# q kept in SBUF and copied from there, and VectorE alone merging the heads, in a fused attention and feed-forward kernel

## Chip, cores, metric

One Trainium2 chip; the program runs on one core. The metric is the time of the program on the device in microseconds, the median of several runs. Lower is better.

## What is computed

`x` is [2, 4096, 256]: 8192 tokens in two batches. Two residual blocks follow each other, each with a layernorm ahead of it and one behind it. The first is a linear attention (16 heads of 16) whose key sums run over all 4096 tokens of a batch, the second three layers with weights of +1 and -1.

```python
q = relu(LN(x) @ Wq.T + bq); k = relu(LN(x) @ Wk.T + bk); v = LN(x) @ Wv.T + bv   # 16 heads of 16
q_ = concat([q * sin, q * cos]); k_ = concat([k * sin, k * cos])                   # by position
kv = einsum('nld,nlm->ndm', k_, v)                                                 # over the whole batch
z  = 1 / maximum(einsum('nld,nd->nl', q_, k_.sum(1)), 1e-4)
x  = x + LN((einsum('nld,ndm->nlm', q_, kv) * z) @ Wo.T + bo)
h  = relu(s0 * concat([LN(x), -LN(x)]) @ K0) * 2                                   # K: +1 or -1
h  = relu(s1 * h @ K1) * 2
x  = x + LN(s2 * h @ K2)
```

## The kernel before, in words

The tokens are cut into 16 chunks of 512 (`NCH = 16`, 8 per batch, `NB = 8`). Each chunk is 4 tiles of 128 tokens (`T = 4`). Every matrix operand is split into a high and a low part, so a product is two or three passes (`passes`, L415 for nearly all products). Every engine has a program of its own, written out by hand in the order in which it runs, and semaphores tie them together. TensorE is PE, VectorE DVE, ScalarE ACT, GpSimd POOL; SP issues all DMAs but the last add to `out`.

Three stages follow each other:

- **The first 8 chunks** (0 to about 122 us, `project` on each engine): load x into the one buffer `xa` (SP `load_x`), its statistics (DVE L1049), the norm (ACT L792), 8 transposes (PE L433), the split (`split_x`), products for k, v (banks ffp, yp) and q (bank wp), q's relu (ACT `keep_q`, L809), and the sums of k times v (PE L470). PE's transposes of the next chunk wait for `keep_q`, since both use the banks wp. DVE turns weights of the feed-forward into f16 beside it (`w0_half_part`, `w1_part`, `w2_whole`).
- **The step to attention** (122 to some 210 us), written out without a loop: attention of chunks 0 to 2, k and v of chunks 8 to 10 and the first feed-forward pass.
- **Loops.** `both(f)` (5 passes, f = 1 to 5, about 58.3 us each) does feed-forward of chunk f, attention of f + 2 and q, k, v of f + 10; `ff_at(f)` (46.7 us each) does the rest without q, k, v.

q's way: attention needs each head's q twice, once times sin and once times cos, on partitions of its own. `keep_q` writes `q_st`, SP's `store_q` writes it twice to the DRAM tensor `q_rows`, and `load_rows(c)` reads it back as `q_dup` [128, 2, 2, 512], even and odd heads apart. POOL (`q_even`, L1520) and DVE (`q_odd`, L1159) multiply it by positions (`pos_rows`) into `qsc`. `q_dup` and `pos_rows` are single buffers, so `load_rows(c)` waits for both products of chunk c - 1:

```python
def load_rows(c):
    src = pick(rows_d, c)
    after(sp, s_qs, c * KE)
    after(sp, s_qc, c * KE)
    sp.dma_start(pos_rows[:], src).then_inc(s_rows, 16)
```

`attend(c)` (PE L499) leaves four banks: even heads in yp, odd heads in a pair of banks called `odd` (wp, acc or ffp). Some of their rows hold denominators. DVE's `merge(c)` takes the odd banks: `den` is a running maximum over masked banks (L1174, L1166), and `att` is the odd bank times a mask plus `num_e` (L1178). `num_e` is the even bank times a mask, made by ACT's `keep_even` (L814). `even_den` then takes the denominators of the even banks. `invert` is a reciprocal of `den` (L1187), `spread` and `quotients` make `att`, `split_att` (ACT L839, DVE L1202) its two parts, and PE's `project_o` the output product.

Semaphores that matter: `s_nm` counts `att` of `merge` (PE waits for it before it writes wp again), `s_ne` counts `num_e`, `s_den` the steps of `den` (before `layer2` writes yp again), `s_atp` attends, `s_qs` and `s_qc` the two products of q. `add_x` (POOL L1527) adds the loaded x (`x1n`, SP `load_xr`) to the normed attention; `store_x1` writes x1n out before the next `load_xr`. `idle_products(n)` are products of zeros without a use in the result.

Of the kernel before, what the change touches and what calls it, by code (L numbers as in the profile page):

```python
# [87 lines left out]
def build(nc, x, wq_t, wkv_t, wo_t, bq, bkv, bo, k0, k1, k2, scales, rows_d, cols_d, ident_d, mask_d, out):  # L88
    ctx = ExitStack()
    with ctx:  # L90
# [32 lines left out]
        q_st = sb("q_st", [P, KE, CH])  # L123
# [15 lines left out]
        qsc = (sb("qsc0", [P, 2, KE, CH]), sb("qsc1", [P, 2, KE, CH]))  # L139
        att = sb("att", [P, KE, CH])  # L140
        num_e = sb("num_e", [P, KE, CH])
        den = sb("den", [P, CH])
        rec = sb("rec", [P, KE, CH])
# [5 lines left out]
        q_rows = nc.dram_tensor("q_rows", [NCH, 2 * P, KE * CH], F32, kind="Internal").ap()  # L149
        raw = qsc[0][:].rearrange("p s h c -> p (s h) c")  # L150
# [5 lines left out]
        h2_lo = sb("h2_lo", [P, KF, CH], F16)  # L156
        fo = sb("fo", [P, T, E])
# [60 lines left out]
        s_x0 = (sem("x0_low_loaded"), sem("x0_high_loaded"))  # L218
        s_xa = sem("xa_loaded")
# [32 lines left out]
        s_qst = sem("q_stored")  # L252
# [6 lines left out]
        s_ne = sem("num_even_kept")  # L259
# [46 lines left out]

        FIRST_LOADS, SCALE_LOADS, LATE_LOADS = 4, 4, 5
# [4 lines left out]
        def _(sp):  # L312
            def load_x(a):
                src = pick(x_c, a)
                sp.wait_ge(s_xn, a * T)
                sp.dma_start(xa[:].rearrange("p t e -> p (t e)"), src).then_inc(s_xa, 16)

            def load_rows(c):
# [33 lines left out]
            sp.dma_start(x_1[:].rearrange("p t e -> p (t e)"), x_c[1]).then_inc(s_xa, 16)  # L352
# [26 lines left out]
            load_x(NB + 2)
            store_q(NB)  # L380
            store_x1(0)
            load_xr(1)
            store_q(NB + 1)
            load_rows(3)
            load_x(NB + 3)
            store_q(NB + 2)
            with sp.Fori(1, NB - 3) as f:
                load_x(f + (NB + 3))
                load_rows(f + 3)
                store_x1(f)  # L390
# [22 lines left out]
        def _(pe):  # L413
# [220 lines left out]
            idle_products(12, ffp[0])  # L634
# [24 lines left out]
            pe.wait_ge(s_den, 2 * G)  # L659
# [23 lines left out]
            pe.wait_ge(s_den, 3 * G)  # L683
# [9 lines left out]
            def both(f, last):  # L693
# [29 lines left out]
                pe.wait_ge(s_den, c * G + 2 * G)  # L723
# [13 lines left out]
            def ff_at(f, attention=True):  # L737
# [22 lines left out]
                if attention:  # L760
                    pe.wait_ge(s_den, c * G + 2 * G)
# [20 lines left out]
        def _(act):  # L782
# [851 lines left out]
```

## Time and profile before

| | |
|---|---|
| median of 3 runs | 977.24 us (976.89 to 977.67) |
| the profiled execution | 979.44 us, of which its span is 977.8 |
| PE busy | 937.5 us, 96% |
| VectorE, ScalarE, GpSimd busy | 645.4, 440.7, 100.5 us |
| mean granted clock of PE | 0.984 of full |
| moved by DMA | 74.65 MB, 76 GB/s on average |

The profile is of one execution. In the rows below, L12 is line 12 of the kernel before; a group is written out<-in by the program's names, and q_st, q_dup, num_e and so on are the tiles named above. "idle before <- releaser" is the time that the engine stood still, and what ended it. The granted clock (PEclk) is in parts of full speed (2.4 GHz), and its lower level of 0.50 is 1.2 GHz. Lengths of SP's rows are the time to issue, not to land.

### The profile page before, as it was taken

How to read it: one execution, taken by the hardware profiler on the slowest of the kernel's cores; microseconds unless marked ns; L12 is line 12 of the kernel's file. 1: busy time of each engine (PE TensorE's matmuls, PEld its weight loads, DVE VectorE, ACT ScalarE, POOL GpSimd, SP SyncE). 2: the span in 40 equal slices, each digit the busy share in tenths (PEclk: the TensorE clock that was granted, in tenths of full speed). 3: DMA queues.
4: the chain of work that ended last, by engine and by line, in shares of the span. 5: the costliest groups of instructions: out<-in, count | busy, mean ns of one | idle time of the engine just before them, and what ended most of it. 6: DMA issues, size and time to landing. Idle time of an engine off the chain costs nothing.

```text
span 977.8 us, 17531 instructions
## 1 busy us (share of the span) xinstructions
PE 937.5 (96%) x6389; PEld 557.2 (57%) x6389; DVE 645.4 (66%) x1508; ACT 440.7 (45%) x876; POOL 100.5 (10%) x126
## 2 busy tenths in 40 slices
PE   9586998999999999999999999999999999999997
PEld 6465765575565656556564555555556464655544
DVE  7385789856675866767667676767585858575333
ACT  5374755554545444545434343444443434344232
POOL 0101011202002020110202020202020202011000
PEclk9888999999999999999999999999999999999999
DMA  7444442133050321403223122121213041111010
GB/s 242 138 141 140 141 144 94 70 93 93 1 161 23 109 73 37 145 0 116 45 80 84 74 45 75 43 97 21 97 21 106 12 118 43 21 43 22 1 22 22
DMA packets 25445, 74.65 MB, mean 76 GB/s; under 512 B 3904, under 2 KB 6720, under 8 KB 25408
## 3 DMA queue, kind: packets, MB, share of 16 engines
q1 hardware_dynamic: 23248, 66.30, 20.5%
q0 software_dynamic: 2160, 7.87, 5.1%
q8 instruction: 22, 0.36, 0.2%
q14 instruction: 15, 0.12, 0.0%
HBM read 41.13 MB, written 33.03 MB: 76 GB/s over the span
## 4 chain that ended last, share of the span: by engine, by line
PE 85%; DMA 5%; DVE 4%; ACT 4%; issue 1%; POOL 0%; SPq 0%; ACTq 0%; DVEq 0%; POOLq 0%
PE ffp L415 36%; PE wp L415 17%; PE acc L415 15%; PE yp L415 12%; DMA xa<-x 4%; PE acc L470 2%; PE wp L519 1%; PE wp L433 1%; ACT ob L792 1%; PE yp L499 1%; DMA q_rows<-q_st 1%; DVE ln_a_stats L1049 1%; ACT xn L792 1%; DVE att L1178 1%; ACT q_st L809 1%
## 5 line engine op out<-in xcount | busy, mean ns | idle before, releaser
L415 PE MATMUL ffp<-h_hi,w 128*128 128x512 f16 x704 | 267.3, 380 | 0.0
L415 PE MATMUL ffp<-h_lo,w 128*128 128x512 f16 x704 | 266.8, 379 | 0.0
L1044 DVE SCALAR_TENSOR_TENSOR h_lo<-ffp,h_hi 128x512 f16<-128x512 f32 x152 | 104.0, 688 | 145.6 <-ACT h_hi L849 145.4
L849 ACT ACTIVATE h_hi<-ffp 128x512 f16<-128x512 f32 x152 | 90.2, 593 | 170.5 <-PE ffp L415 170.4
L415 PE MATMUL acc<-h_hi,w 128*128 128x512 f16 x320 | 121.4, 379 | 0.0
L415 PE MATMUL acc<-h_lo,w 128*128 128x512 f16 x320 | 121.3, 379 | 0.0
L415 PEld LDWEIGHTS ffp<-h_hi,w 128*128 128x128 f16 x704 | 68.8, 98 | 88.9 <-issue 11.2
L415 PEld LDWEIGHTS ffp<-h_lo,w 128*128 128x128 f16 x704 | 69.0, 98 | 77.2
L415 PE MATMUL yp<-w,h_hi 128*128 128x256 f16 x496 | 110.4, 273 | 0.0
L415 PE MATMUL yp<-w,h_lo 128*128 128x256 f16 x496 | 110.2, 272 | 0.0
L1533 POOL DMA_DIRECT2D out<-fo x15 | 13.4, 892 | 562.6 <-ACT fo L855 526.4
L833 ACT ACTIVATE v_f<-kv,pos_cols 128x264 f32<-128x264 f32 x112 | 49.1, 509 | 34.5 <-DVE kv L1102 34.2
L1527 POOL TENSOR_TENSOR x1n<-ob,x1n 128x256 f32<-128x256 f32 x64 | 44.5, 719 | 139.7 <-ACT ob L792 139.7
L415 PEld LDWEIGHTS acc<-h_hi,w 128*128 128x128 f16 x320 | 31.3, 98 | 42.4 <-issue 6.7
L415 PEld LDWEIGHTS yp<-w,h_hi 128*128 128x128 f16 x496 | 48.5, 98 | 9.6 <-DVE h_lo L1044 2.5
L1187 DVE RECIPROCAL den<-den 128x512 f32<-128x512 f32 x16 | 53.6, 3349 | 0.1
L415 PEld LDWEIGHTS yp<-w,h_lo 128*128 128x128 f16 x496 | 48.6, 98 | 7.0
L415 PEld LDWEIGHTS acc<-h_lo,w 128*128 128x128 f16 x320 | 31.3, 98 | 35.9
L1044 DVE SCALAR_TENSOR_TENSOR h_lo<-acc,h_hi 128x512 f16<-128x512 f32 x40 | 27.5, 688 | 36.0 <-ACT h_hi L849 35.1
L415 PE MATMUL ffp<-x_hi,w 128*128 128x512 f16 x128 | 48.7, 380 | 1.3 <-DVE h_lo L1044 0.9
L1520 POOL TENSOR_TENSOR qsc<-q_dup,pos_rows 128x512 f32<-128x512 f32 x32 | 40.1, 1275 | 90.3 <-DMA q_dup<-q_rows 86.7
L415 PE MATMUL wp<-x_hi,w 128*128 128x512 f16 x128 | 48.5, 379 | 0.0
(245 smaller groups left out, 1679.8 us busy)
## 6 DMA issues: line engine op xcount, KB each, us to landing
q_rows<-q_st SPq DMA_DIRECT2D x32, 512.0 KB
q_dup<-q_rows SPq DMA_DIRECT2D x32, 512.0 KB
x1n<-x SPq DMA_DIRECT2D x16, 512.0 KB, 3.4
out<-x1n SPq DMA_DIRECT2D x15, 512.0 KB, 14.0
out<-fo POOLq DMA_DIRECT2D x15, 512.0 KB, 5.5
xa<-x SPq DMA_DIRECT2D x14, 512.0 KB, 7.6
pos_rows<-pos_rows_in SPq DMA_DIRECT2D x16, 256.0 KB, 8.7
h_hi<-k SPq DMA_DIRECT2D x2, 512.0 KB, 8.1
```

The lines of the kernel that those rows point to most:

```text
L415: return nc.tensor.matmul(dst, lhs, rhs, start=start, stop=stop)
L433: last = nc.tensor.transpose(banks[h][:, t * P:(t + 1) * P], xn[:, t, h * P:(h + 1) * P], ident[:])
L470: last = nc.tensor.matmul(acc[u // (P // PW)][r, 0:2 * VW], k_f[:, t, u * PW:(u + 1) * PW], v_f[:, t, u].rearrange("p s c -> p (s c)"), st ...
L499: last = nc.tensor.matmul(bank_d[cols:cols + PW, :], hm[rows:rows + PW, d // 2, d % 2, :], qsc[side(c)][rows:rows + PW, d // 2, d % 2, :], ...
L792: nc.scalar.activation(dst[:, t, :], src[:, t, :], ACT.Identity, bias=ln.nmr[:, t:t + 1], scale=ln.rstd[:, t:t + 1]).then_inc(done, 1)
L833: nc.scalar.activation(v_f[:, t, :, s, :], kv[:, t, NP:2 * NP, :], ACT.Copy, scale=at).then_inc(s_vs, 1)
L849: nc.scalar.activation(dst, hidden_bank(n, second)[:], ACT.Relu).then_inc(s_hh, 1)
L1044: return nc.vector.scalar_tensor_tensor(out=dst, in0=src, scalar=scalar, in1=hi, op0=sign_op, op1=ALU.subtract)
L1187: nc.vector.reciprocal(den[:], den[:]).then_inc(s_rden, 1)
L1520: nc.gpsimd.tensor_tensor(qsc[side(c)][:, 0, h, :], q_dup[:, 0, h, :], pos_rows[:], ALU.mult).then_inc(s_qs, 1)
L1527: nc.gpsimd.tensor_tensor(x1n[:, t, :], ob[:, t, :], x1n[:, t, :], ALU.add).then_inc(s_x1n, 1)
L1533: pool.dma_start(dst, fo[:].rearrange("p t e -> p (t e)"), accum_op=ALU.add).then_inc(s_free, 16)
```

## The change

- **q stays in SBUF.** `q_all` [128, 2, 4096] holds the q of 8 chunks and replaces `q_st`; `q_rows`, `store_q` and the semaphore s_qst are gone. `load_rows(c, pos)` fills `q_dup` by 16 DMAs from `q_all`, each of 16 partitions and 64 KB.
- **Loads.** `load_x(2)` goes ahead of the five loads of feed-forward weights and waits only for the norm of chunk 0; x of chunk 1 has a semaphore of its own.
- **Merge.** `keep_even` and `num_e` are gone. DVE writes `att` from the odd bank by a mask (`merge_num`) and adds the even bank by a mask in `even_den`. `s_ne` now counts these sums, and PE waits for it where it waited for `s_den`.
- **qsc.** Its first buffer shares the memory of `h2_lo` and is used by chunk 0 alone, so that `q_even(2)` and `q_odd(2)` now wait for `attend(1)`.
- **Reciprocal.** `invert` works in two halves.
- **Orders in the step to attention.** ACT: `split_att(0)` between the halves of `keep_q(NB)`, `split_att(1)` ahead of `scale_v(NB + 1)`. PE: 5 idle products instead of 12 ahead of `project_o(0)`. DVE: the two halves of `invert(1)` after `hidden(0, 0)` and `hidden(0, 5)`, `q_odd(2)` ahead of `spread`, `relu_k` ahead of `split_att(1, 0)`, `hidden(0, 9)` amid the merge of chunk 2.

```diff
-        q_st = sb("q_st", [P, KE, CH])
+        q_all = sb("q_all", [P, KE, L])
...
+        qsc0 = h2_lo[:].bitcast(F32).rearrange("p k c -> p (k c)")
+        qsc = (qsc0.rearrange("p (s h c) -> p s h c", s=2, h=KE), qsc1[:])
...
         def side(c):
-            return c % 2 if isinstance(c, int) and c < 4 else 1
+            return 0 if isinstance(c, int) and c == 0 else 1
         def attended(c):
-            return c - 1 if isinstance(c, int) and c < 4 else c
+            return 0 if isinstance(c, int) and c < 2 else c
...
-                rows_c = pick(q_rows, c).rearrange("(g e r) f -> e g r f", e=2, r=PW)
-                sp.wait_ge(s_qst, c * 32 + 32)
-                for e in range(2):
-                    sp.dma_start(q_dup[:, e].rearrange("p k c -> p (k c)"), rows_c[e]).then_inc(s_qd, 16)
-
-            def store_q(a):
-                rows_a = pick(q_rows, a).rearrange("(m t r) f -> t m r f", t=2, r=HD)
-                sp.wait_ge(s_q, a * KE + KE)
-                for t in range(2):
-                    sp.dma_start(rows_a[t], q_st[:].rearrange("p k c -> p (k c)")).then_inc(s_qst, 16)
+                sp.wait_ge(s_q, c * KE + KE)
+                for g in range(P // PW):
+                    for e in range(2):
+                        for t in range(2):
+                            r, n = g * PW + t * HD, g * PW + e * HD
+                            sp.dma_start(q_dup[r:r + HD, e], q_all[n:n + HD, :, bass.ds(pos * CH, CH)]).then_inc(s_qd, 16)
...
-            idle_products(12, ffp[0])
+            idle_products(5, ffp[0])
...
-                pe.wait_ge(s_den, c * G + 2 * G)
+                pe.wait_ge(s_ne, c * KE + 2 * KE)
...
-            def keep_even(c):
-                act.wait_ge(s_atp, c + 1)
-                for k in range(KE):
-                    nc.scalar.activation(num_e[:, k, :], yp[k][:], ACT.Copy, scale=low_half).then_inc(s_ne, 1)
...
-            keep_q(NB, ffp)
-            split_x(NB + 1)
+            keep_q(NB, 0, ffp, (0,))
             split_att(0, 0)
             split_att(0, 1)
-            keep_even(1)
+            keep_q(NB, 0, ffp, (1,))
+            split_x(NB + 1)
...
+            def merge_num(c, k, odd=wp):
+                nc.vector.tensor_scalar(att[:, k, :], odd[k][:], high_half, None, ALU.mult).then_inc(s_nm, 1)
...
             def even_den(c, ks=range(KE)):
                 for k in ks:
                     fold_den(c, KE + k, yp[k])
+                    dve.wait_ge(s_nm, c * KE + k + 1)
+                    nc.vector.scalar_tensor_tensor(out=att[:, k, :], in0=yp[k][:], scalar=low_half, in1=att[:, k, :],
+                                                   op0=ALU.mult, op1=ALU.add).then_inc(s_ne, 1)
...
-                nc.vector.reciprocal(den[:], den[:]).then_inc(s_rden, 1)
+                for i in parts:
+                    m = slice(i * CH // 2, (i + 1) * CH // 2)
+                    nc.vector.reciprocal(den[:, m], den[:, m]).then_inc(s_rden, 1)
```

Three places show how rows move.

On the SP queue, after the loads of the small tables; before, from the first weight load (h_lo and h_hi<-k are the feed-forward weights):

```order
L361 DMA h_lo<-k 128x4x256
L363 DMA h_hi<-k 128x4x256
L364 DMA h_hi<-k 128x4x256
L365 DMA h_lo<-k 128x4x64
L366 DMA h_lo<-k 128x4x64
L316 DMA xa<-x 128x1024
L332 DMA q_rows<-q_st 8x16x1024 x2
L322 DMA pos_rows<-pos_rows_in 128x512
L326 DMA q_dup<-q_rows 128x1x1024 x2
L338 DMA x1n<-x 128x1024
L316 DMA xa<-x 128x1024
L332 DMA q_rows<-q_st 8x16x1024 x2
```

The same place in the changed program:

```order
L317 DMA xa<-x 128x1024
L359 DMA h_lo<-k 128x4x256
L361 DMA h_hi<-k 128x4x256
L362 DMA h_hi<-k 128x4x256
L363 DMA h_lo<-k 128x4x64
L364 DMA h_lo<-k 128x4x64
L323 DMA pos_rows<-pos_rows_in 128x512
L329 DMA q_dup<-q_all 16x2x512 x16
L335 DMA x1n<-x 128x1024
L317 DMA xa<-x 128x1024 x3
```

The load of chunk 2 has moved ahead of the weights, the stores of q are gone, and 16 copies stand where two reads stood; three loads of x follow each other with nothing between them.

On DVE, the merge and the reciprocal of chunk 0; before:

```order
L1174 TENSOR_SCALAR den<-ffp,mask 128x512
L1178 SCALAR_TENSOR_TENSOR att<-ffp,mask,num_e 128x512
L1166 SCALAR_TENSOR_TENSOR den<-ffp,mask,den 128x512
L1178 SCALAR_TENSOR_TENSOR att<-ffp,mask,num_e 128x512
L1166 SCALAR_TENSOR_TENSOR den<-yp,mask,den 128x512 x2
L1187 RECIPROCAL den<-den 128x512
```

And in the changed program:

```order
L1152 TENSOR_SCALAR den<-ffp,mask 128x512
L1158 TENSOR_SCALAR att<-ffp,mask 128x512
L1145 SCALAR_TENSOR_TENSOR den<-ffp,mask,den 128x512
L1158 TENSOR_SCALAR att<-ffp,mask 128x512
L1145 SCALAR_TENSOR_TENSOR den<-yp,mask,den 128x512
L1169 SCALAR_TENSOR_TENSOR att<-yp,mask,att 128x512
L1145 SCALAR_TENSOR_TENSOR den<-yp,mask,den 128x512
L1169 SCALAR_TENSOR_TENSOR att<-yp,mask,att 128x512
L1176 RECIPROCAL den<-den 128x256
L1176 RECIPROCAL den<-den 128x256
```

The odd half no longer reads num_e, and two operations have joined the even half.

On ACT, after k and v of chunk 8 in the step to attention; before:

```order
L809 ACTIVATE q_st<-ffp,bq_col 128x512 x2
L802 ACTIVATE xt_hi<-wp 128x512 x2
L839 ACTIVATE att_hi<-att 128x512 x2
L814 ACTIVATE num_e<-yp,mask 128x512 x2
L785 ACTIVATE ln_o_std<-ln_o_var,eps_col 128x4
```

And in the changed program:

```order
L796 ACTIVATE q_all<-ffp,bq_col 128x512
L822 ACTIVATE att_hi<-att 128x512 x2
L796 ACTIVATE q_all<-ffp,bq_col 128x512
L791 ACTIVATE xt_hi<-wp 128x512 x2
L774 ACTIVATE ln_o_std<-ln_o_var,eps_col 128x4
```

The high part of `att` now comes between the halves of q, and the even merge of chunk 1 is gone.

## Rows read from the trace of the kernel before

**Rows 1.** The page, part 1: busy us (share) xinstructions.

```profile
PE 937.5 (96%) x6389; PEld 557.2 (57%) x6389; DVE 645.4 (66%) x1508; ACT 440.7 (45%) x876; POOL 100.5 (10%) x126
```

**Rows 2.** The waits of PE, whole span: us in total, times, longest.

```profile
PE wp L433 <- ACT q_st L809: 22.2, 4, 14.1
PE wp L415 <- DVE att L1178: 5.2, 6, 1.7
...
PE ffp L415 <- DVE h_lo L1044: 0.9, 1, 0.9
```

**Rows 3.** PE in order of time, the transposes of x: start, us, what [idle before].

```profile
53.14 1.97 PE L433 MATMUL wp<-ident,xn 128*128 128x128 f32 x8 [14.06 <-ACT q_st L809]
...
65.10 1.04 PE L433 MATMUL wp<-ident,xn 128*128 128x128 f32 x8
...
76.11 1.09 PE L433 MATMUL wp<-ident,xn 128*128 128x128 f32 x8 [0.16 <-ACT q_st L809]
...
94.57 1.96 PE L433 MATMUL wp<-ident,xn 128*128 128x128 f32 x8 [7.50 <-ACT q_st L809]
...
107.84 1.03 PE L433 MATMUL wp<-ident,xn 128*128 128x128 f32 x8
...
120.30 1.09 PE L433 MATMUL wp<-ident,xn 128*128 128x128 f32 x8
```

**Rows 4.** The chain that ended last, 28 to 47 us: start, us, what.

```profile
28.58 17.82 DMA xa<-x
```

**Rows 5.** The tile xa, its last line.

```profile
DMA to landing us min/median/max: 2.7/4.3/17.8
```

**Rows 6.** The SP queue in order of time.

```profile
17.16 1.48 SPq L332 DMA_DIRECT2D q_rows<-q_st  x2
...
26.77 1.25 SPq L326 DMA_DIRECT2D q_dup<-q_rows  x2
...
29.06 3.67 SPq L332 DMA_DIRECT2D q_rows<-q_st  x2
...
641.82 1.33 SPq L326 DMA_DIRECT2D q_dup<-q_rows  x2
```

**Rows 7.** Stretches: us, PE, PEld, DVE, ACT, POOL busy, PEclk, DMA share, GB/s.

```profile
18.00:20.00 2.00, 2.00 (x12) 1.65 (x11) 1.49 (x3) 2.00 (x5) 0.00 (x0) 1.00 1.20 298
44.00:50.00 6.00, 0.00 (x0) 0.00 (x0) 3.44 (x16) 1.38 (x4) 2.48 (x2) 0.50 0.25 104
124.00:126.00 2.00, 1.52 (x32) 0.29 (x32) 1.97 (x8) 0.00 (x0) 0.00 (x0) 0.61 0.50 174
```

**Rows 8.** PE and DVE in order of time, in `both`, near 415 us.

```profile
417.25 0.50 PE L415 MATMUL wp<-wkv_hi,xt_hi 128*128 128x512 f32 x1 [0.69 <-DVE att L1178]
...
413.20 0.74 DVE L1174 TENSOR_SCALAR den<-wp,mask 128x512 f32<-128x512 f32 x1
415.12 0.75 DVE L1178 SCALAR_TENSOR_TENSOR att<-wp,mask,num_e 128x512 f32<-128x512 f32 x1 [1.18 <-ACT num_e L814]
415.79 0.74 DVE L1166 SCALAR_TENSOR_TENSOR den<-wp,mask,den 128x512 f32<-128x512 f32 x1
```

**Rows 9.** PE, POOL and DVE in order of time, the step to attention.

```profile
137.39 2.76 PE L415 MATMUL ffp<-zero_w 128*128 128x512 f16 x12
...
178.63 0.39 PE L415 MATMUL wp<-wo_hi,att_hi 128*128 128x256 f32 x1 [1.73 <-DVE att L1178]
...
147.25 2.83 POOL L1527 TENSOR_TENSOR x1n<-ob,x1n 128x256 f32<-128x256 f32 x4 [2.96 <-ACT ob L792]
...
157.78 3.35 DVE L1187 RECIPROCAL den<-den 128x512 f32<-128x512 f32 x1
```

**Rows 10.** POOL, ACT and PE in order of time, in the loop without q.

```profile
669.01 2.77 POOL L1527 TENSOR_TENSOR x1n<-ob,x1n 128x256 f32<-128x256 f32 x4 [6.97 <-ACT ob L792]
...
630.87 2.07 ACT L792 ACTIVATE ob<-x1n,ln_nmr,ln_rstd 128x256 f32<-128x256 f32 x4 [1.57 <-DVE ln_nmr L1076]
...
635.94 1.04 PE L519 MATMUL wp<-ident,ob 128*128 128x128 f32 x8
```

More of the change, by code:

```diff
@@ L314, in load_x, with load_rows @@
                 src = pick(x_c, a)
-                sp.wait_ge(s_xn, a * T)
+                sp.wait_ge(s_xn, T if isinstance(a, int) and a == 2 else a * T)
                 sp.dma_start(xa[:].rearrange("p t e -> p (t e)"), src).then_inc(s_xa, 16)
-            def load_rows(c):
+            def load_rows(c, pos):
                 src = pick(rows_d, c)
@@ L878, in _ @@
             norm_x(1, x_1)
-            keep_q(0)
+            keep_q(0, 0)
             split_x(1)
@@ L891, in project @@
                 norm_x(a + 1)
-                keep_q(a)
+                keep_q(a, a)
                 split_x(a + 1)
@@ L903, in _ @@
             norm_x(NB)
-            keep_q(a)
+            keep_q(a, a)
             for t in range(T):
@@ L910, in _ @@
             std(ln_a, NB + 1)
-            act.wait_ge(s_scales, 16 * SCALE_LOADS)
-            keep_even(0)
             norm_x(NB + 1)
@@ L925, in _ @@
             norm(ln_2, 0, ob, x1n, s_xn2)
-            keep_q(NB + 1, acc)
+            keep_q(NB + 1, 1, acc)
             split_x2(0)
@@ L930, in _ @@
             hidden(0, 8)
-            for t in range(T):
-                scale_v(NB + 1, t, 1, 1)
             split_att(1, 0)
             split_att(1, 1)
+            scale_v(NB + 1, 0, 1, 1)
+            scale_v(NB + 1, 1, 1, 1)
             hidden(0, 9)
-            keep_even(2)
+            scale_v(NB + 1, 2, 1, 1)
+            scale_v(NB + 1, 3, 1, 1)
             hidden(0, 10)
@@ L956, in _ @@
             norm_x(NB + 3)
-            keep_q(NB + 2)
+            keep_q(NB + 2, 2)
             hidden(0, 15)
@@ L973, in both @@
                 norm(ln_o, c, ob, ob, s_on)
-                keep_even(c + 1)
                 hidden(f, 10)
@@ L989, in both @@
                 hidden(f, 14)
-                keep_q(a)
+                keep_q(a, pos)
                 hidden(f, 15)
@@ L1003, in ff_at @@
                 norm(ln_o, c, ob, ob, s_on)
-                if attention:
-                    keep_even(c + 1)
                 std(ln_2, c)
@@ L1167, in fold_den, with odd_den @@
                                                op0=ALU.mult, op1=ALU.max).then_inc(s_den, 1)
+            def odd_den(c, k, odd=wp):
+                if k == 0:
+                    dve.wait_ge(s_atp, c + 1)
+                    nc.vector.tensor_scalar(den[:], odd[0][:], mask[:, 0:1], EPS_DEN, ALU.mult, ALU.max).then_inc(s_den, 1)
+                else:
+                    fold_den(c, k, odd[k])
+            def merge_num(c, k, odd=wp):
+                nc.vector.tensor_scalar(att[:, k, :], odd[k][:], high_half, None, ALU.mult).then_inc(s_nm, 1)
             def merge(c, odd=wp):
-                dve.wait_ge(s_atp, c + 1)
                 for k in range(KE):
-                    if k == 0:
-                        nc.vector.tensor_scalar(den[:], odd[0][:], mask[:, 0:1], EPS_DEN, ALU.mult, ALU.max).then_inc(s_den, 1)
-                    else:
-                        fold_den(c, k, odd[k])
-                    dve.wait_ge(s_ne, c * KE + k + 1)
-                    nc.vector.scalar_tensor_tensor(out=att[:, k, :], in0=odd[k][:], scalar=high_half, in1=num_e[:, k, :],
-                                                   op0=ALU.mult, op1=ALU.add).then_inc(s_nm, 1)
+                    odd_den(c, k, odd)
+                    merge_num(c, k, odd)
             def even_den(c, ks=range(KE)):
@@ L1352, in _ @@
             even_den(1, (1,))
-            invert(1)
             for n in range(0, 8):
                 hidden(0, n)
-            dve.wait_ge(s_rden, 2)
+                if n in (0, 5):
+                    invert(1, (n // 5,))
+            q_odd(2)
+            dve.wait_ge(s_rden, 2 * 2)
             spread()
-            q_odd(2)
             quotients(1)
             hidden(0, 8)
-            split_att(1, 0)
             dve.wait_ge(s_kr, (NB + 1) * T)
@@ L1364, in _ @@
                 relu_k(NB + 1, t, 1)
+            split_att(1, 0)
             split_att(1, 1)
+            odd_den(2, 0)
             hidden(0, 9)
             dve.wait_ge(s_atl, 2 * KE)
-            merge(2)
+            merge_num(2, 0)
+            odd_den(2, 1)
+            merge_num(2, 1)
             even_den(2)
```

71 lines of the change are left out of this document (31 added, 40 removed).

## The prediction

> **What bounds the kernel now.** I read the page first: TensorE (PE) is busy 96% of the span [rows 1]. So only its idle time, the time in which it runs slowly, and the few products that the change takes out can be won. The list of PE's waits says where it idles: 22.2 us in 4 waits for `keep_q` at the transposes of x (L433), and 5.2 us in 6 waits for VectorE's merge (L1178) [rows 2]. PE's order of time gives each of the first kind: 14.06 us before the transposes at 53.14, 7.50 before those at 94.57, 0.16 at 76.11 [rows 3]; the fourth, 0.5 us near 28 us, follows VectorE's own order and stays. `keep_q` is named because it ends last. The chain of waits shows what was late: a load of xa that took 17.82 us [rows 4], and a second like it stands before the second wait; the shortest load of xa took 2.7 us and the middle one 4.3 [rows 5]. They are long because they stand behind q's trip through DRAM on the same queue: the stores of q_st and the reads of q_dup [rows 6]. From 44 to 50 us the engines moved 104 GB/s at a share of 0.25, and PE's clock stood at 0.50; at 18 to 20 us the weights went at 298 GB/s [rows 7].
>
> The Trainium skill ("DMA: Bandwidth & Descriptors", "Why a DMA increments its semaphore by 16 and not by 1") says that a transfer runs on as many engines as the largest number up to 16 that divides the slowest dimension of both sides. A read of q_dup has a slowest dimension of 4 on the DRAM side, thus 4 of 16 engines; by that rule, the trace agrees: a quarter share, 104 GB/s.
>
> **The first 8 chunks, where most of it lies.** The change removes 8 stores of q (1 MB each) from this stage and puts load 2 ahead of the weights; it turns the 2 reads per `load_rows` into 16 copies of 64 KB within SBUF. Without a late load PE sets the pace. One chunk takes 76.11 - 65.10 - 0.16 = 10.85 us, the last step 120.30 - 107.84 = 12.46 [rows 3]. PE is ready for the transposes of chunk 3 at 53.14 - 14.06 = 39.08. Then chunk 8's stand at 39.08 + 4 x 10.85 + 12.46 = 94.9 instead of 120.3: 25.4 us. Of this 21.7 are the three waits and 3.7 is the clock: the steps 53.14 to 65.10 and 94.57 to 107.84 take 11.96 and 13.27 us, since PE had stood still and came back at the lower of its levels (0.50 is 1.2 GHz) [rows 3, 7]. In the steps without a late load no wait of PE for VectorE or ScalarE is in rows 2, so neither sets a longer pace.
>
> What could be late next is load 3, which now stands behind 16 copies and the load of x1n. It must land by about 32.4: at 53.14 the transposes came 6.7 us after the landing at 46.4 (28.58 + 17.82) [rows 3, 4], and PE is ready at 39.1. The trace has no copy within SBUF, so I bound one. Issue: 0.63 us each as for the pair at 26.77 (1.25 us), 0.74 at 17.16, and at worst 1.84 as at 29.06, when the queue was full [rows 6]. Drain: 1 MB takes 3.5 us at 298 GB/s and 10.1 at 104 [rows 7]; the weights still queued ahead are in by about 19.7 (my estimate from their size and the 298 GB/s). With 0.63 the copies go out from 17.2 (after `keep_q(0)`) to 27.3, load 3 at 27.7, and it lands at 32.0 with the middle latency of 4.3 [rows 5]: no loss. If the drain goes at 104 GB/s and starts at 19.7, the copies end at 29.8 and the next 1 MB (x1n and x) lands at 34: loss 1.7. I take 1.0, between these two, as 0.63 is the row nearest in shape. Load 6 stands behind the second set of copies: they start about 1.5 us after load 5 goes out and take 10.1, load 6 is due 10.85 after load 5: cost nothing, with some 2 us to spare. Load 10, behind the third, is needed 14 us later: nothing. Stage gain: **24.4**, with ends 21.5 and 25.4 for issues of up to 0.75 us.
>
> The Trainium skill ("SBUF — State Buffer", "Door 1: The DMA port swizzle") speaks against such copies: 16 partitions reach 4 of 16 ports, measured there at 104 GB/s. By the rule the sum has the loss of 1.7 instead of 1.0, so 949.9; no row here tests it.
>
> **From the step to attention up to the loops.** (a) Chunk 0's merge: VectorE adds two even merges of 0.66 (`den` and `att` rows start that far apart [rows 8]), loses nothing else: att is ready 1.3 us later. (b) ScalarE now does `split_att(0)` ahead of the second half of `keep_q(NB)`; that ends near 139.6. PE waits for it, runs 5 idle products of 0.23 instead of 12 (2.76 in all [rows 9]) and starts `project_o(0)` at 140.8 instead of 137.39 + 2.76 = 140.2: 0.6 later. (c) `q_even(2)` now waits for `attend(1)`, and runs on POOL just ahead of `add_x(0)`, which stood at 147.25 [rows 9]: 2.5 us after about 145.3, so `add_x(0)` starts 0.3 later than (b) alone gives, 0.9 in all. (d) The reciprocal of chunk 1, 3.35 us ahead of the first `h_lo` [rows 9], is halved and moved behind it, against one more even merge: `h_lo(0)` is ready 1.8 us earlier even with (c), and PE, which had waited 0.9 for it [rows 2], is where it was. (e) The wait of 1.73 us before `project_o(1)` [rows 9] hung on ScalarE's `scale_v` standing ahead of `split_att(1)`; now it stands behind, but VectorE has 2.5 us more ahead of its merge (the halved reciprocals and `q_odd(2)`). I work out 178.4 for the end of the merge, against 178.6: gain 0.2. Sum of (a) to (e): **+0.2**, ends -3 (below) and +1.7 (the whole wait).
>
> **The loop with both kinds of work**, 5 passes. The odd merge starts at 413.20, stands 1.18 us for num_e from ScalarE, and PE waits 0.69 for it at 417.25 [rows 8]. Now four operations 0.66 apart end at 415.9, before PE's 416.56. Gain 5 x 0.69 = **3.45**, which with the 1.73 above are the 6 waits of rows 2. The even operations double, from 1.5 to 2.9 us, and take up the time of the wait: the next `h_lo` stays within 0.2 us.
>
> **The loop without q** has no wait of PE in rows 2. Its cover is the reload of x1n, which stands behind `load_rows`: copies from 641.8 [rows 6], 10.1 us, then the store and the reload of 512 KB each, 4.3 each as the middle load of that size [rows 5], so by 661 against 669.01, when POOL needs it [rows 10]. Cost nothing. Dropping `keep_even` takes 1.2 us per chunk from ScalarE, which has time: nothing.
>
> **Sum**: 24.4 + 0.2 + 3.45 = 28.0 us. The profiled execution took 979.44 (its span of 977.8 and 1.6 around it), so 951.4; the median of the runs shown, 977.24, is 2.2 us lower: **949.2**.
>
> **The rivals.**
> A. *The clock in the step to attention falls.* PE now stands still from 137.4 to 139.6, where 12 idle products had filled the time. For: after the pause before the first attend the clock stood at 0.61 on average from 124 to 126 us [rows 7]. Against: it stood at full again behind the pause of 1.73 us at 178.63 [rows 9], by the page's line of the clock. It would double the 24 products of `project_o(0)`: 3 us, thus 952.2.
> B. *The copies go out at about 1.1 us each*, between 0.63 and 1.84 [rows 6]. For: 48 of them in this stage, and the row with the full queue. Then load 3 lands at 39.9 (7.5 late, against the 1.0 taken) and load 6 some 5.5 late: 12 less, 961.
> C. *Slower: each copy holds the queue for 1.84 us* [rows 6], 29.4 us per `load_rows`. Load 3 lands at 51.7, load 6 at 101, and the stage ends 11 us later than before. In the loop without q the copies end at 671.2, x1n is back near 679.8, 10.8 after POOL's 669.01; the norm of x2 ends 3.0 us before PE's transposes (630.87 + 2.07 against 635.94) [rows 10], so 7.8 are lost in each of 7 passes, 55. In all 977.2 + 11 + 55 - 3.5, about 1040. It decides from about 1.2 us per copy in the loop, and the whole turns slower than before from about 1.6. Against: the pair at 26.77 went out in 1.25 us, with other transfers queued [rows 6].
> The Trainium skill ("SBUF — State Buffer", "The DMA setup-cost knee") gives a fixed cost of about 2 us per transfer and advises one large one. If that cost were paid in series, C would follow; no row shows it in series.
> D. *The change does not remove what made the loads late* (they are slow by themselves, not by q's traffic). For: only their place in the queue ties them to it. Against: 4.3 us when the queue is free. Then only 3.65 are won: 973.6.
>
> **How the numbers follow.** Forecast 0.66 (946.6 to 952), A 0.12, B 0.12, C 0.05, D 0.05. The number is that of the likeliest. The lower end, 946, is all of 25.4 + 1.7 + 3.45; the upper, 961, takes in A and B and leaves out C, D and the worse part of B. Less than 0.2% (2 us) can't be told from no change here. Faster: the forecast, A, B and D less one hundredth for their mixtures, 0.94; same 0.01; slower 0.05.
>
> **What would show it.** Right: no wait over 2 us of PE before the transposes of x; chunk 8's near 95 to 96; the clock at full up to 120 us less 25; no wait for the merge in the loop; a pair of copies issued in about 1.3 us. Wrong: `load_rows` taking over 16 us on the queue (B, C), POOL waiting for x1n in the loop without q (C), a clock below full near 112 to 118 us (A), loads of xa still over 10 us (D), or PE's step per chunk over 11 us with VectorE ahead of it.

## The result

| | before | changed |
|---|---|---|
| median of the runs timed side by side | 977.45 us (976.89 to 977.89) | 952.70 us (952.45 to 952.79) |
| ratio, 95% interval | | 0.9747 (0.9730 to 0.9764) |
| profiled execution, its span | 979.44, 977.8 us | 952.45, 950.8 us |
| mean granted clock of PE | 0.984 | 0.996 |
| moved by DMA | 74.65 MB | 57.89 MB |

Faster by 24.75 us in the medians and by 27.0 between the two profiled executions, where the sum of the prediction was 28.0.

### The profile after

Part 1 of the page (busy us, share, instructions), to be held against [rows 1], and the line of PE's clock in 40 slices:

```profile
PE 931.2 (98%) x6382; PEld 553.4 (58%) x6382; DVE 673.6 (71%) x1556; ACT 420.9 (44%) x844; POOL 100.9 (11%) x126
...
PEclk9999999999999999999999999999999999999999
```

The waits of PE (us in total, times, longest), against [rows 2]:

```profile
PE wp L422 <- ACT q_all L796: 2.0, 2, 1.5
...
PE wp L508 <- ACT ob L781: 2.0, 1, 2.0
PE ffp L404 <- ACT q_all L796: 2.0, 1, 2.0
...
PE acc L404 <- DVE att L1158: 1.0, 1, 1.0
...
PE wp L404 <- DVE att L1158: 0.5, 1, 0.5
```

The 22.2 us before the transposes of x have become 2.0, and none of the 5 waits for the merge in `both` is left. L796 is `keep_q`, L1158 the odd merge, L781 the norm, L508 `transpose_x2`. Now PE in order of time, against [rows 3] and [rows 9]: the transposes of chunks 3 and 8, the idle products, `project_q(9)`, the transposes of x2 of chunk 0, and `project_o(1)`:

```profile
40.76 1.09 PE L422 MATMUL wp<-ident,xn 128*128 128x128 f32 x8 [1.52 <-ACT q_all L796]
...
96.23 1.09 PE L422 MATMUL wp<-ident,xn 128*128 128x128 f32 x8
...
115.36 1.25 PE L404 MATMUL ffp<-zero_w 128*128 128x512 f16 x5 [2.00 <-ACT q_all L796]
...
127.27 0.50 PE L404 MATMUL acc<-xt_hi,wq_hi 128*128 128x512 f32 x1 [1.00 <-DVE att L1158]
...
132.35 1.06 PE L508 MATMUL wp<-ident,ob 128*128 128x128 f32 x8 [2.03 <-ACT ob L781]
...
154.66 0.39 PE L404 MATMUL wp<-wo_hi,att_hi 128*128 128x256 f32 x1 [0.45 <-DVE att L1158]
```

A way to see where time went, when a program has fixed landmarks, is to take the same row of PE in both traces. These are starts in us of the first attend (L499 before, L488 now) and of transposes of x2 (L519, L508), and what each stretch took:

| stretch | before | changed | difference | forecast |
|---|---|---|---|---|
| to attend(0) | 124.48 | 100.42 | -24.06 | -24.4 |
| attend(0) to x2(0) | 29.80 | 31.93 | +2.13 | the step |
| x2(0) to x2(1) | 55.95 | 54.51 | -1.44 | in all -0.2 |
| x2(1) to x2(6), 5 passes of `both` | 281.30 | 276.45 | -4.85 | -3.45 |
| x2(6) to x2(7) | 51.02 | 51.03 | 0 | 0 |
| x2(7) to x2(14), 7 passes of `ff_at` | 326.84 | 328.04 | +1.20 | 0 |
| x2(14) to the end | 108.41 | 108.42 | 0 | 0 |
| span | 977.8 | 950.8 | -27.0 | -28.0 |

SP's queue, against [rows 6]: start, us, what. The 16 copies of a `load_rows` go out in 11.52 and 10.36 us, 0.72 and 0.65 each on average (in the first set 14 of the 16 follow each other at 0.65 to 0.67, the first took 0.82, and one, issued at 22.70, held the queue for 1.58); load 3 is the first of the row at 29.50, and no load of xa takes over 6.4 us:

```profile
17.31 11.52 SPq L329 DMA_DIRECT2D q_dup<-q_all  x16
28.88 0.58 SPq L335 DMA_DIRECT2D x1n<-x  x1
29.50 19.57 SPq L317 DMA_DIRECT2D xa<-x  x3
...
50.54 10.36 SPq L329 DMA_DIRECT2D q_dup<-q_all  x16
```

One thing here no step of the prediction had. VectorE in order of time, behind `project_o(0)`, and POOL in the same stretch:

```profile
121.03 1.15 DVE L1034 TENSOR_TENSOR ln_o_d<-ln_o_stats 128x4 f32<-128x4 f32 x1
122.11 0.15 DVE L1035 TENSOR_TENSOR ln_o_d<-ln_o_stats 128x4 f32<-128x4 f32 x1
122.18 1.26 DVE L1037 TENSOR_TENSOR ln_o_d<-ln_o_stats 128x4 f32<-128x4 f32 x1
123.48 0.16 DVE L1039 TENSOR_TENSOR ln_o_d<-ln_o_d 128x4 f32<-128x4 f32 x1
```

```profile
120.87 2.55 POOL L1514 TENSOR_TENSOR qsc<-q_dup,pos_rows 128x512 f32<-128x512 f32 x2 [22.44 <-PE acc L488]
```

Operations on 128 x 4 numbers, normally 0.16 us, take 1.15 and 1.26, and they end at 122.18 and 123.44: the middle and the end of POOL's pair `q_even(2)`, which the change put there. The group of L1037 in the loops shows the same in 7 of 16 (mean 627 ns, where L1035 beside it has 155).

### The profile page after: what moved, and what is told of

The parts are those of the page before. It is cut to its first block, busy times and chain, and to the rows that moved or that the text cites. A ratio compares the mean times of both kernels' runs of the same rounds, so it can differ in the third digit from the quotient of the medians.

```text
span 950.8 us, 17760 instructions
## 1 busy us (share of the span) xinstructions
PE 931.2 (98%) x6382; PEld 553.4 (58%) x6382; DVE 673.6 (71%) x1556; ACT 420.9 (44%) x844; POOL 100.9 (11%) x126
## 2 busy tenths in 40 slices
DMA packets 29157, 57.89 MB, mean 61 GB/s; under 512 B 7616, under 2 KB 10432, under 8 KB 29120
## 4 chain that ended last, share of the span: by engine, by line
PE 73%; DVE 18%; issue 5%; ACT 2%; SPq 1%; DMA 1%; DVEq 0%; ACTq 0%
PE ffp L404 33%; PE wp L404 17%; PE yp L404 13%; PE acc L404 4%; DVE den L1176 3%; DVE h_lo L1023 3%; PE acc L459 2%; DVE ln_stats L1028 1%; DVE den L1145 1%; PE wp L422 1%; SPq L329 1%; PE yp L488 1%; DVE qsc L1138 1%; DVE att L1169 1%; DVE x_lo L1216 1%
## 5 line engine op out<-in xcount | busy, mean ns | idle before, releaser
L1176 DVE RECIPROCAL den<-den 128x256 f32<-128x256 f32 x32 | 53.9, 1722 | 0.0
L404 PE MATMUL wp<-x_lo,w 128*128 128x512 f16 x128 | 48.5, 379 | 0.0
L404 PE MATMUL ffp<-x_lo,w 128*128 128x512 f16 x128 | 48.5, 379 | 0.0
```

Of the source, the lines that this page charges most:

```text
L404: return nc.tensor.matmul(dst, lhs, rhs, start=start, stop=stop)
L1176: nc.vector.reciprocal(den[:, m], den[:, m]).then_inc(s_rden, 1)
```

## Experiments

The twelve runs each had 5 rounds beside the kernel before (medians 977.6 to 978.3). Ratios are to that kernel; the changed kernel stands at 0.9747.

### What the change is made of

**e1_merge_alone**, on the kernel before:

```diff
-  dve.wait_ge(s_ne, c * KE + k + 1)
-  scalar_tensor_tensor(out=att[:, k], in0=odd[k], scalar=high_half, in1=num_e[:, k], mult, add) -> s_nm
+  tensor_scalar(att[:, k], odd[k], high_half, None, mult) -> s_nm
   # even_den:
   fold_den(c, KE + k, yp[k])
+  scalar_tensor_tensor(out=att[:, k], in0=yp[k], scalar=low_half, in1=att[:, k], mult, add) -> s_ne
-  keep_even(...)                       # on ScalarE, everywhere
```

PE waits for `s_ne` where it waited for `s_den`, as in the changed kernel.

> The kernel before with one part of the change: VectorE merges even and odd heads alone (the odd bank by its mask first, then the even one added), keep_even gone from ScalarE, q still by way of DRAM, orders as before. My account: PE's 5 waits of 0.69 us for the merge in `both` go (3.45), the wait of 1.73 us before project_o(1) goes or stays, chunk 0's att comes up to 1.3 us later: 2.5 to 5 us less than the kernel before, and no wait of PE for att in `both`. Rival: the two even merges of 0.66 us more make VectorE late for the next h_lo, and nothing or less than 1 us is won.

Measured 975.75 us, 0.9972 (0.9963 to 0.9982): 2.7 us less, at the lower end of what I expected, and no wait for att in `both`. In its profile the 5 passes of `both` take 276.41 us instead of 281.30 and the 7 of `ff_at` 327.84 instead of 326.84, as in the changed kernel. So both of these differences belong to the merge: 4.9 won in one loop, 1.0 to 1.2 lost in the other.

**e2b_round_trip**, the changed kernel with q's way by DRAM, the rest of the change kept:

```diff
+  store_q(a, pos)                      # 2 stores per chunk, at the old places of SP's program
-  16 x sp.dma_start(q_dup[r:r + HD, e], q_all[n:n + HD, :, cols]).then_inc(s_qd, 16)
+  sp.wait_ge(s_qst, c * 32 + 32)
+  for e in range(2):
+      sp.dma_start(q_dup[:, e].rearrange("p k c -> p (k c)"), rows_c[e]).then_inc(s_qd, 16)
```

> The changed kernel with q's whole round trip put back (q stored to DRAM by 2 transfers, q_dup read from there by 2, which wait for the stores), merge and all orders of the change kept, load 2 of xa ahead of the weights. My account: the waits of PE before the transposes of chunks 3 and 6 return with 12 to 22 us and the clock with 2 to 4: 15 to 25 us more than the changed kernel. Rival, that the place of load 2 did most of it: under 10 us more.

Measured 977.05 us, 0.9989 (0.9980 to 0.9998), 24.3 more than the changed kernel: q's way is most of the gain. In the profiles 23.61 us of the difference stand before attend(0) (124.03 against 100.42); the rest is where PE's clock fell in the step behind it, of which more under e9 and e11. PE's wait before the transposes of chunk 3 is back:

```profile
53.52 1.96 PE L438 MATMUL wp<-ident,xn 128*128 128x128 f32 x8 [13.75 <-ACT q_all L812]
```

**e2_stores_back**, the changed kernel with the stores alone. Nobody reads what they write; the copies within SBUF stay.

```diff
+  for t in range(2):                   # store_q(a, pos), at the old places of SP's program
+      sp.dma_start(rows_a[t], q_all[:, :, bass.ds(pos * CH, CH)]).then_inc(s_qst, 16)
```

> The changed kernel, which also stores q to DRAM twice per chunk as before (1 MB, nobody reads it or waits for it; q_dup is still copied within SBUF). If bytes queued ahead of the loads made them late, loads 3 and 6 of xa are late again: PE waits 4 to 6 us before the transposes of chunk 3 and 2 to 5 us before those of chunk 6, plus up to 1 us by the clock: 7 to 11 us more than the changed kernel. If it was the round trip (the reads waiting for the stores on SP's queue, and what stands behind them), the time is that of the changed kernel within 1 us.

Measured 967.5 us, 0.9890 (0.9875 to 0.9905): 14.8 more, above my 7 to 11, and far from the rival's 1. SP's queue, start, us, what:

```profile
18.00 1.55 SPq L337 DMA_DIRECT2D q_rows<-q_all  x2
...
22.25 13.15 SPq L331 DMA_DIRECT2D q_dup<-q_all  x16
35.45 0.59 SPq L343 DMA_DIRECT2D x1n<-x  x1
36.08 0.43 SPq L319 DMA_DIRECT2D xa<-x  x1
```

The stores push the start of the copies from 17.3 to 22.3 and make the first three of them slow (1.34, 2.50 and 0.91 us from one start to the next, 0.65 from then on), so load 3 goes out at 36.08 instead of 29.50, and PE waits 8.71 us for it. Nobody waits for the stores: their place in the queue and their bytes alone cost 14.8 of the 24.3 us of the whole trip.

**e3_load_order_back**, the changed kernel, SP:

```diff
-  load_x(2)                            # ahead of the five loads of k0, k1, k2
...
+  load_x(2)                            # behind them
   load_rows(0, 0)
```

> The changed kernel with load 2 of xa behind the weights again. My account: worth nothing, within 1 us of the changed kernel, since load 3 stands behind the same bytes either way. Rival: load 2 was on the path, and the transposes of chunk 2 come 1 to 5 us later than 28.5.

Measured 953.1 us, 0.9747 (0.9734 to 0.9760): worth nothing. The transposes of chunk 2 stand at 29.04 instead of 28.53, those of chunk 3 at 40.54 instead of 40.76.

### What a copy costs

**e5_copies_in_halves**, the changed kernel, 32 copies of 32 KB for 16 of 64 KB:

```diff
-  sp.dma_start(q_dup[r:r + HD, e], q_all[n:n + HD, :, cols]).then_inc(s_qd, 16)
+  for k in range(KE):
+      sp.dma_start(q_dup[r:r + HD, e, k], q_all[n:n + HD, k, cols]).then_inc(s_qd, 16)
```

> The changed kernel with each copy of 64 KB cut in two of 32 KB (32 copies per load_rows, the same bytes). If what sets 0.65 to 0.78 us per copy is the issue, the 32 take 20 to 24 us on SP's queue, load 3 of xa goes out at about 38 to 41 and PE waits 9 to 13 us more before the transposes of chunk 3, and load 6 is late as well: 12 to 25 us more than the changed kernel. If it is the bytes (1 MB at about 100 GB/s into 16 partitions each), the 32 take 10.4 to 12.5 us as the 16 do, and the time is within 1 us of the changed kernel.

Measured 988.88 us, 1.0107 (1.0092 to 1.0123): slower than before. SP's queue, then the windows (us, PE, PEld, DVE, ACT, POOL busy, PEclk, DMA share, GB/s) of a stretch in which only copies move:

```profile
17.26 20.98 SPq L330 DMA_DIRECT2D q_dup<-q_all  x32
...
60.41 20.46 SPq L330 DMA_DIRECT2D q_dup<-q_all  x32
```

```profile
64.00:68.00 4.00, 3.89 (x35) 3.12 (x32) 3.86 (x18) 3.53 (x10) 0.00 (x0) 1.00 0.24 53
```

The same stretch of the changed kernel, where the second `load_rows` is under way:

```profile
54.00:58.00 4.00, 4.00 (x18) 3.27 (x19) 3.86 (x18) 3.54 (x10) 0.00 (x0) 1.00 0.68 104
```

0.64 to 0.66 us per copy at either size (the second set of the changed kernel, both sets here), and half the rate at half the size: the issue sets the pace, and the 104 GB/s of the changed kernel are 64 KB per 0.65 us, not what the engines can move. It lost 36 us where I had expected 12 to 25, since I had left out the second of the two places where they lie: PE's waits for late loads (10.74 before chunk 3, 7.13 before chunk 6), and the loop without q, where `load_rows` takes 22.24 us, POOL waits 66.3 us in 7 times for x1n, and a pass takes 49.4 us instead of 46.87. That is the mechanism of rival C, at a lower price.

**e11_half_on_pool**, the changed kernel; 8 of chunk 0's copies go out from POOL's queue, and load 3 goes ahead of x1n's:

```diff
+  pool.wait_ge(s_q, KE)                # ahead of q_even(0); SP issues g = 0, 1 only
+  for g in (2, 3): ... pool.dma_start(q_dup[r:r + HD, e], q_all[n:n + HD, :, 0:CH]).then_inc(s_qd2, 16)
-  load_rows(0, 0); load_xr(0); load_x(3)
+  load_rows(0, 0); load_x(3); load_xr(0)
```

> The changed kernel with 8 of chunk 0's 16 copies issued by POOL's queue beside SP's, and load 3 of xa ahead of the load of x1n. If the issue on SP's queue (0.65 to 0.72 us per copy) is what makes load 3 late, load 3 goes out at about 27.4 (when xa is free) instead of 29.5, and PE's wait before the transposes of chunk 3 falls from 1.5 to under 0.3: 1.2 to 2 us less than the changed kernel. Rival: the copies are held by the engines or ports that move them, both queues then share the same rate, and load 3 lands as late as before.

Measured 951.61 us, 0.9731 (0.9714 to 0.9747), 1.6 less by the ratio and 1.1 by the medians; the intervals of the two kernels overlap, so it is the trace that shows the gain. SP's queue, and PE's transposes of chunk 3, now with no wait; then a window while both queues' copies move:

```profile
17.82 5.64 SPq L330 DMA_DIRECT2D q_dup<-q_all  x8
27.33 0.35 SPq L318 DMA_DIRECT2D xa<-x  x1
```

```profile
39.03 1.04 PE L424 MATMUL wp<-ident,xn 128*128 128x128 f32 x8
```

```profile
23.00:25.00 2.00, 2.00 (x10) 1.65 (x10) 1.86 (x12) 0.93 (x3) 0.00 (x0) 1.00 1.04 263
```

PE reaches these transposes 1.73 us earlier. All 16 copies had been issued by 23.5, and the engines moved 263 GB/s: two and a half times the 104 of one queue. SP's queue then stood free until load 3 at 27.33, so it was the shorter row of copies, and not the swap with x1n's load, that let load 3 out in time.

The span is only 0.9 us shorter, though: x2(0) to x2(1) takes 55.37 instead of 54.51. The transposes of x2 behind PE's pause of 2.02 us take 1.94 instead of 1.06, and the clock is at 0.65 and 0.50 from 130 to 134, where the changed kernel's profile has 1.00. So there is a third place where the clock can fall, besides the two under e9.

### Who stops whom in the step to attention and in the loop

**e4_q_even_2_later**, the changed kernel, POOL's program:

```diff
-  q_even(2); add_x(0); add_x(1)
+  add_x(0); pool.wait_ge(s_xn2, T); q_even(2); add_x(1)
```

> The changed kernel with one thing moved: POOL does q_even(2) behind add_x(0) and the norm of x2, instead of ahead of it. In the changed kernel two small operations of VectorE's variance of ln_o take 1.15 and 1.26 us instead of 0.16, each up to the end of one of POOL's two q_even operations. If POOL's operation stops VectorE's, both are back at about 0.16, the variance is ready 2 us earlier, PE's wait of 2.03 us before transpose_x2(0) falls to about 1 us or less, and the time is 1 to 2 us less than the changed kernel. If the two long operations have another cause, they stay long or the time stays.

Measured 950.56 us, 0.9716 (0.9698 to 0.9733), 3.0 less by the ratio and 2.1 by the medians. The intervals of the two kernels touch (0.9730 to 0.9733), but the trace is plain: the two operations are short, PE waits 1.23 us instead of 2.03 before x2(0), and its wait of 1.00 before `project_q(9)` is gone:

```profile
123.01 0.17 DVE L1034 TENSOR_TENSOR ln_o_d<-ln_o_stats 128x4 f32<-128x4 f32 x1
123.09 0.16 DVE L1035 TENSOR_TENSOR ln_o_d<-ln_o_stats 128x4 f32<-128x4 f32 x1
123.17 0.16 DVE L1037 TENSOR_TENSOR ln_o_d<-ln_o_stats 128x4 f32<-128x4 f32 x1
```

**e9_q_even_behind_norm**, the changed kernel, POOL's loop without q:

```diff
-  pool.wait_ge(s_x1n, f * T + 2 * T)
+  pool.wait_ge(s_xn2, f * T + 2 * T)
   q_even(f + 3)
```

> The changed kernel with one wait of POOL changed in the loop without q: q_even(f + 3) waits for the norm of x2, not for x1n alone, so it starts some 5 us later. If its overlap with VectorE's variance is what makes the third ln_d operation take 1.23 us in each pass and each pass 0.17 us longer than before (46.87 against 46.69), the operation takes 0.16 us, the pass 46.6 to 46.7, and 7 passes give 1.2 to 1.4 us. If the two added even merges of 0.66 us alone make VectorE late, the pass stays at 46.87.

A pass takes 46.69 us, as before the change, and the group of L1037 (busy us, mean ns) is short:

```profile
L1037 DVE TENSOR_TENSOR ln_d<-ln_stats 128x4 f32<-128x4 f32 x16 | 2.5, 156 | 0.0
```

So the two added even merges cost nothing by themselves in this loop. The loss is a meeting of two operations, seen in the profile of the changed kernel, POOL's `q_even` and VectorE's third variance operation:

```profile
597.55 2.50 POOL L1514 TENSOR_TENSOR qsc<-q_dup,pos_rows 128x512 f32<-128x512 f32 x2 [0.34 <-POOL x1n L1521]
598.85 1.23 DVE L1037 TENSOR_TENSOR ln_d<-ln_stats 128x4 f32<-128x4 f32 x1
```

In the kernel before the same operation had come just behind POOL's pair, which ends at 627.92:

```profile
625.42 2.50 POOL L1520 TENSOR_TENSOR qsc<-q_dup,pos_rows 128x512 f32<-128x512 f32 x2 [0.32 <-POOL x1n L1527]
627.93 0.15 DVE L1058 TENSOR_TENSOR ln_d<-ln_stats 128x4 f32<-128x4 f32 x1
```

The chain in the changed kernel: the operation stands from 598.85 to 600.08, the `h_lo` behind it comes 1.1 us later than before against the same landmark, and PE starts `layer2` 0.24 late. Measured 951.86 us, 0.9727 (0.9711 to 0.9743), 2.0 less by the ratio and 0.8 by the medians; the 1.2 of the trace lies between. The intervals of the two kernels overlap, so here too the trace carries the reading.

Its profile shows a second thing. `q_even(2)` is untouched, yet attend(0) to x2(0) takes 33.42 us, 1.5 more than in the changed kernel. PE in order of time, and the windows behind:

```profile
115.38 1.63 PE L404 MATMUL ffp<-zero_w 128*128 128x512 f16 x5 [3.29 <-ACT q_all L796]
```

```profile
114.00:116.00 2.00, 0.62 (x3) 0.31 (x4) 1.54 (x4) 2.00 (x5) 0.00 (x0) 1.00 0.00 0
116.00:118.00 2.00, 2.00 (x9) 1.62 (x8) 1.13 (x2) 0.30 (x1) 0.00 (x0) 0.53 0.00 0
118.00:120.00 2.00, 2.00 (x13) 2.00 (x12) 0.39 (x1) 0.00 (x0) 0.00 (x0) 0.62 0.00 0
```

The clock falls to its lower level (0.50 is 1.2 GHz) behind this pause; it had done so in e4 too (0.60 and 0.55 from 116 to 120). In the changed kernel's own profile it had fallen earlier, behind the pause before the first attend (0.55 and 0.59 from 100 to 104), so PE came later to the second, paused 2.00 and kept its clock, as this window of it shows:

```profile
116.00:118.00 2.00, 2.00 (x17) 1.83 (x16) 1.11 (x2) 0.28 (x1) 0.00 (x0) 1.00 0.00 0
```

The two cases cost 31.93 us (e3: 31.92) and 33.42 (e2: 33.45). Which one an execution gets differs between profiles of programs that have the same code in this step: the changed kernel, e3 and e11 have the first, e2, e2b, e5 and e9 the second. Why is open. Held against e9, which has the same case, e4 has 31.37: 2.05 less, the two stopped operations.

**e8_keep_q_first**, the changed kernel, ScalarE's order as before:

```diff
-  keep_q(NB, 0, ffp, (0,)); split_att(0, 0); split_att(0, 1); keep_q(NB, 0, ffp, (1,)); split_x(NB + 1)
+  keep_q(NB, 0, ffp); split_att(0, 0); split_att(0, 1); split_x(NB + 1)
```

> The changed kernel with ScalarE doing both halves of keep_q(NB) ahead of split_att(0), as before (the 5 idle products stay). By the trace PE then has its idle products done when att_lo comes, and project_o(0) starts 0.6 to 1.0 us earlier: 0.5 to 1.1 us less than the changed kernel. Rival: the half of keep_q delays split_att, att_lo comes as much later, or the clock falls in the longer pause: no gain or a loss.

Measured 952.16 us, 0.9736 (0.9715 to 0.9757): not told apart from the changed kernel. The step takes 31.10 us instead of 31.93, with a pause of 0.79 for att_lo in the place of 2.00: the 0.8 are in the trace. The times don't show them. In this profile attend(0) stood 1.94 later, from a wait of 2.38 for load 3 on, and x2(0) to x2(1) took 55.62 instead of 54.51, with the clock at 0.67 and 0.50 from 134 to 138: the third fall, as in e11.

**e13_idle_in_pause**, the changed kernel, PE:

```diff
-  pe.wait_ge(s_q, (NB + 1) * KE); idle_products(5, ffp[0])
+  pe.wait_ge(s_vs, (NB * T + 3) * 2); idle_products(12, acc[0]); pe.wait_ge(s_q, (NB + 1) * KE)
```

> The changed kernel with PE's idle products moved into its pause before project_o(0) (12 of them, into the bank acc0, ahead of the wait for keep_q, instead of 5 behind it). In the profiles of two kernels with this step unchanged PE paused 3.29 us there and the granted clock behind it was 0.53 to 0.62 from 116 to 120 us; where the clock had fallen already at the first attend (100 to 104), the pause was 2.0 us and the clock stayed at full. If the pause makes the clock fall, it now stays at full from 110 to 126 us, project_o(0) starts some 0.8 us earlier, and the time is 1 to 2.3 us less than the changed kernel. If not, the clock is low there as before, and at most 0.8 us is won.

Measured 952.59 us, 0.9748 (0.9730 to 0.9765): no gain in the times. `project_o(0)` starts 0.53 us nearer to attend(0), but in this profile the clock had fallen at the first attend (0.66 and 0.50 from 100 to 104), so it doesn't tell whether the products would have held it in the other case. That stays open.

### Together

**e10_three_orders**: e4, e9 and e8 at once.

> The changed kernel with three of the edits at once: POOL's q_even(2) behind the norm of x2, POOL's q_even in the loop without q behind that norm, and ScalarE's keep_q(NB) ahead of split_att(0). If the three costs are separate, their sum of 2.0 (the stopped variance), 1.2 (7 passes of 0.17) and 0.5 to 1.5 (the pause before project_o(0), with or without the fall of the clock behind it) is won: 948 to 949.5 against the 952.7 of the changed kernel. If they hide each other (one wait takes the place of the other), it is at 950 or above.

Measured 949.13 us, 0.9709 (0.9693 to 0.9726): 3.6 to 3.7 less. The step takes 29.03 us, a pass 46.68. The 29.03 is the 31.93 of the changed kernel less e4's 2.05 and e8's 0.83 within 0.02: the costs were separate.

**e12_all**: these and e11.

> The changed kernel with the three moved orders (q_even twice, keep_q(NB)) and with half of chunk 0's copies on POOL's queue and load 3 ahead of x1n's. If all add up: 3.5 to 4.7 by the orders and 1.2 to 2 by the copies, 946.5 to 948. If a stage gained is lost behind it: above 948.5.

Measured 947.77 us, 0.9694 (0.9678 to 0.9710), 5.2 less by the ratio and 4.9 by the medians: the fastest of the kernels here, though its interval overlaps that of e10. Chunk 3's transposes stand at 38.97, the step takes 29.04 us, a pass 46.69.

## Why the prediction was right, and where it was not

- **The first 8 chunks: right in mechanism and size** (24.06 against 24.4). e2b brings the waits back, e2 shows that bytes ahead of the loads suffice. The first set of copies took 11.5 us where I took 10.1: 0.3 of that by the steady pace (0.65 for my 0.63), most of the rest by the one copy that held the queue for 1.58. So load 3 landed at 33.83, 1.4 after it was due, and PE waited 1.52 where I took a loss of 1.0. e5 and e11 say what sets the pace: issue, not drain. The bound of 104 GB/s that I took for the drain only met the pace of the issue: e5 moved 53 GB/s with the same partitions, and e11's two queues 263. The Trainium skill ("SBUF — State Buffer", "Door 1: The DMA port swizzle") gives 104 GB/s for a transfer of 16 partitions; the copies of the changed kernel agree with that number, 104, but by e5 it is not what set their time. Another page of the Trainium skill ("Perfetto Trace Analysis", "What "DMA-bound" means") names the case found: where the issuing engine's own track is solid with DMA slices, the bound is the sequencer that generates the descriptors, and those slices are not the movement of the data. The trace agrees: 32 copies stand on SP's track in 20.98 us, with at most 0.05 us between two of them.
- **The step to attention: missed, in (c) and (e).** `project_o(0)` came 0.1 us later against attend(0) (15.84 us behind it, 15.73 before), where (b) had 0.6. (c) moved `q_even(2)` and priced it by POOL's time alone, 0.3. What it cost was VectorE's: 2.05 us. The Trainium skill ("SBUF — State Buffer", "Who interferes with whom") says that a VectorE instruction with two inputs in SBUF contends with a GpSimd instruction that reads SBUF, and that the later one is blocked for the whole of the other; the trace agrees, with 1.15, 1.26 and 1.23 us for 0.16. (e) forecast 0.2 for the wait before `project_o(1)`; it fell from 1.73 to 0.45. (d) had its direction right: the wait for the first `h_lo` fell from 0.93 to 0.17. A wait of 0.48 before the next transposes of x is new, and x2(0) to x2(1) gave 1.44 in all. The whole step came to +0.69 instead of -0.2.
- **Rival A, priced at 3 us and given 0.12, is not in the changed kernel's own profile:** the clock is at 1.00 from 114 to 120. But its mechanism is real. In the profiles of e2, e2b, e5 and e9 the clock falls behind this very pause, and the step then costs 1.5 us more than with the fall at the attend, which the kernel before had too [rows 7]: half of the 3. The median, 952.70, stands beside the rival's 952.2 and 0.7 above the band of 946.6 to 952 that I gave my own account; that is chance, since the items here make it up.
- **`both`: right place, term too small.** 5 x 0.69 was the idle time of [rows 8]; each pass gave 0.97. In the trace of before the product ahead of that wait starts at 416.18 and the one behind it at 417.25, and against the same landmark (x2's transposes ahead of it) the changed kernel has the latter 1.08 us earlier and the next 0.99. So this wait cost its idle time and about 0.3 us more, the overlap lost between products that stop and start again.
- **`ff_at`: wrong sign.** I forecast 0, with x1n's reload as the cover to watch. That cover held: the reload goes out at 629.33, 21.28 us behind x2's transposes, and before it was 21.04. What was lost, 7 x 0.17, was the same meeting of POOL and VectorE as in (c): the wait for num_e, 1.18 us, had kept VectorE's variance just behind POOL's `q_even`, and without it the two met. e9 shows it. With `both`, 4.85 - 1.20 = 3.65 stands against 3.45, by two errors that cancel.
- **From the profiled execution to the median.** The profiled execution of before took 2.0 to 2.2 us more than its medians, and I carried 2.2 over. That of the changed kernel took 952.45, its median is 952.70. This is the largest part of the 3.5 us between forecast and result: 1.0 lies in the terms (27.0 for 28.0), 2.5 in this offset. What varies in the kernel before no run shows; kernels without its long waits vary too (e8's five times go from 951.06 to 955.88).
- Rivals B and C: the copies went out at 0.65 to 0.78 us each on average, far from the 1.1 and 1.84 that they took from rows of other transfers. e5 shows C's mechanism at a lower price: it decided from "about 1.2 us per copy in the loop", 19 us per `load_rows`; at 22.24 a pass lost 2.5. Rival D is excluded: no load of xa takes over 6.4 us.

## What to carry to other kernels

- When an operation of GpSimd moves, or VectorE's work moves against it, lay the two in order of time side by side and look for VectorE operations with two SBUF inputs within it: even one of 0.16 us stands until GpSimd's ends. It costs nothing to start GpSimd's work a few microseconds later when its result has slack.
- A row of many small DMAs on one queue is priced per transfer, here 0.65 us at 64 KB and 0.64 at 32 KB; what stands behind them pays. Halve the count or use a second queue before halving the bytes.
- Take a wait away and ask which two things it had kept apart. And carry no offset between one profiled execution and the median over to another kernel.

## What the runs showed of the hardware

- A copy within SBUF of 16 partitions holds SP's queue for 0.65 us from one start to the next (16 in 10.36 us) and for 0.69 on average in the loops (16 in 11.04 us); at 32 KB it is 0.64 to 0.69. The higher averages of the first sets, 0.72 with weights in flight and 0.82 with stores to DRAM in flight, come from one to three copies that stood longer (1.58 us; 1.29, 2.46 and 0.87), not from a slower pace. POOL's queue issued 8 in 4.28 us.
- In `both` a wait that the profile shows as 0.69 us idle cost 0.97 per pass; at `layer2` in the loop without q the start came 0.24 us late.
- A VectorE operation of 0.16 us with two inputs in SBUF stood for 1.15, 1.26 and 1.23 us, each time to within 0.1 us of the end of an operation of POOL's on SBUF.
- The clock can fall behind a pause of 2.03 us (before attend(0)), only behind the next (3.29 us, before `project_o(0)`), or, in addition, behind the one of 2.02 before x2's transposes, where it costs some 0.9 us (e11). This differs between profiles of programs with the same code in that step.
